# Attention probabilities computed keys-first with a shift found from a product of high parts, in a fused transformer block

**Profile.** One profiled execution on the slowest core, in us unless ns is written; L12 is line 12 of the kernel. 1 busy time (PEld: TensorE's weight loads), 2 busy tenths in 40 slices (PEclk: granted clock), 3 DMA queues, 4 the chain that ended last, 5 costly groups with the idle time before them and its releaser, 6 DMA issues.

```text
span 1121.9 us, 25978 instructions
## 1 busy us (share of the span) xinstructions
PE 902.5 (80%) x9531; PEld 784.2 (70%) x9531; DVE 809.1 (72%) x1688; ACT 827.0 (74%) x2151; POOL 557.2 (50%) x678
## 2 busy tenths in 40 slices
PE   2636657989797979797989889897979797979664
PEld 1525446878686869696878778786869686868552
DVE  1568867878686868777777878787868787776732
ACT  1445645888888788988787878888888878787824
POOL 1254623555564645556454645555647465563211
PEclk9757787999898989899999989899989898999986
DMA  5321101121212212121112122212121221211100
GB/s 135 105 74 29 48 15 44 48 53 48 53 49 58 49 39 62 42 61 41 45 46 55 46 56 49 52 46 57 49 58 48 48 55 43 58 40 35 32 19 10
DMA packets 67165, 56.07 MB, mean 50 GB/s; under 512 B 15896, under 2 KB 65760, under 8 KB 67040
## 3 DMA queue, kind: packets, MB, share of 16 engines
q1 hardware_dynamic: 66128, 53.99, 19.5%
q10 hardware_dynamic: 912, 0.43, 0.2%
HBM read 16.62 MB, written 4.19 MB: 19 GB/s over the span
## 4 chain that ended last, share of the span: by engine, by line
PE 57%; ACT 22%; DVE 8%; issue 8%; POOL 2%; DMA 2%; SPq 1%; ACTq 0%; POOLq 0%; DVEq 0%
PE bank L1077 43%; PE bank L1257 8%; ACT quant L767 5%; ACT pr L703 5%; ACT quant L776 3%; ACT pt_hi L711 2%; PE bank L1208 2%; DVE quant L916 2%; DMA xf<-L_attn_x_in 1%; ACT late L782 1%; ACT stage_r L751 1%; ACT stage_c L746 1%; ACT qraw L742 1%; PE bank L1221 1%; PE bank L1166 1%
## 5 line engine op out<-in xcount | busy, mean ns | idle before, releaser
L703 ACT ACTIVATE pr<-bank,ebias,small 128x256 f32<-128x256 f32 x512 | 284.4, 568 | 37.9 <-DVE ebias L968 37.7
L711 ACT ACTIVATE pt_hi<-bank 128x512 f16<-128x512 f32 x256 | 153.3, 599 | 116.0 <-PE bank L1257 97.8
L965 DVE TENSOR_REDUCE nmax<-bank 128x2 f32<-128x512 f32 x256 | 175.1, 684 | 69.2 <-PE bank L1077 64.8
L1257 PE MATMUL bank<-ident,pr 128*128 128x128 f32 x1024 | 163.1, 287 | 68.4 <-ACT pr L703 68.3
L809 DVE SCALAR_TENSOR_TENSOR pt_lo<-bank,pt_hi 128x512 f16<-128x512 f32 x256 | 173.7, 684 | 28.5 <-ACT pt_hi L711 28.5
L1257 PEld LDWEIGHTS bank<-ident,pr 128*128 128x128 f32 x1024 | 123.7, 147 | 84.2 <-ACT pr L703 78.8
L1077 PE MATMUL bank<-c_hi,pt_hi 128*128 128x64 f16 x1024 | 123.2, 198 | 36.8 <-DVE pt_lo L809 36.8
L609 POOL TENSOR_TENSOR rp<-qraw,trig 128x512 f32<-128x512 f32 x64 | 83.0, 1297 | 133.2 <-ACT qraw L742 125.4
L1077 PE MATMUL bank<-k_hi,q 128*128 128x256 f16 x512 | 117.4, 295 | 21.0 <-ACT pr L703 18.7
L1077 PEld LDWEIGHTS bank<-c_hi,pt_hi 128*128 128x128 f16 x1024 | 98.4, 101 | 44.6 <-DVE pt_lo L809 42.3
L1077 PE MATMUL bank<-c_lo,pt_hi 128*128 128x64 f16 x1024 | 122.9, 198 | 0.0
(11 more groups left out here) (182 smaller groups left out, 2683.5 us busy)
## 6 DMA issues: line engine op xcount, KB each, us to landing
q<-stage_c SPq DMA_DIRECT2D x64, 128.0 KB, 2.5
q<-stage_r SPq DMA_DIRECT2D x256, 32.0 KB, 1.9
late<-stage_c SPq DMA_DIRECT2D x64, 128.0 KB, 2.5
late<-stage_r SPq DMA_DIRECT2D x256, 32.0 KB, 1.9
xb<-L_attn_x_in SPq DMA_DIRECT2D x16, 256.0 KB, 3.2
out<-ob SPq DMA_DIRECT2D x16, 256.0 KB, 2.2
xf<-L_attn_x_in SPq DMA_DIRECT2D x15, 256.0 KB, 2.9
wo_n<-L_attn_w_o_in SPq DMA_DIRECT2D x4, 512.0 KB, 5.0
```

Source lines behind the costliest of these rows:

```text
L703: last = act.activation(pr[h % 2][:, t, :], l_bank[h % 2][:, S * t:S * (t + 1)], ACT.Exp, scale=inv_s, bias=ebias[:, h % 2, t:t + 1], accu ...
L711: act.activation(pt_hi[h % 2][:].rearrange("p k s -> p (k s)"), t_bank[h % 2][:], ACT.Copy, scale=PLIFT).then_inc(pt_hi_ready, 1)
L965: dve.tensor_reduce(nmax[:, h % 2, :, 0], l_bank[h % 2][:].rearrange("p (t s) -> p t s", t=QT), AX.X, ALU.max, negate=True).then_inc(max_f ...
L1257: last = pe.transpose(t_bank[h % 2][:, S * k + P * t:S * k + P * (t + 1)], pr[h % 2][:, t, tok(k)], ident[:])
```

**Timings so far.**

| stretch, us | PE busy | DVE busy | ACT busy | POOL busy | granted clock |
|---|---|---|---|---|---|
| 0 to 100 | 40.03 | 51.74 | 33.75 | 33.81 | 0.74 |
| 100 to 165 | 41.77 | 49.15 | 38.36 | 32.47 | 0.86 |
| 165 to 365 | 171.94 | 150.64 | 157.88 | 100.94 | 0.92 |
| 365 to 565 | 179.86 | 156.85 | 165.40 | 114.71 | 0.95 |
| 565 to 765 | 177.10 | 154.33 | 166.52 | 113.69 | 0.95 |
| 765 to 965 | 176.04 | 152.35 | 162.70 | 107.24 | 0.94 |
| 965 to 1040 | 67.50 | 57.20 | 61.10 | 39.52 | 0.95 |
| 1040 to 1122 | 48.29 | 36.79 | 41.25 | 14.79 | 0.81 |
| whole span | 902.54 | 809.06 | 826.96 | 557.16 | 0.909 |

**Task.**

```python
c_q = _rms(x @ w_q_down.T, q_norm_w)                 # 192
c_kv = _rms(x @ w_kv_down.T, kv_norm_w)              # 64
q_nope, q_rope = heads of c_q; k_rope = rope(x @ w_k_rope.T)
attn = einsum('bhqd,bhkd->bhqk', q, k) * scale       # 16 heads, 256 x 256
attn = softmax(attn, axis=-1)
out = einsum('bhqk,bhkd->bhqd', attn, v) -> w_o
x = x + out
x = x + down(gelu(up(layernorm(x)) + up_bias)) + down_bias
```

**Change tried.**

- The logits of a head are computed with keys on the partitions: the weights are k_hi and k_lo, the queries are the moving operand, 3 products for each half of the keys as before. A fourth product into the same PSUM tile, of `pick` (which selects rows) and `rows` (bf16, 256 wide), adds to every query's column its negated row maximum (as a high and a low bf16 part) and a constant.
- The row maxima are found from a product of the high parts alone, q_hi times k_hi, with queries on the partitions ("M", 2 matmuls for each head, into a bank of their own), reduced on VectorE as before. The maxima of 4 heads are then split ("bias", VectorE), transposed ("B", 2 transposes on PE), and copied into `rows` ("shift", ACT), once for each group of 4 heads, 64 times in all. This runs 4 heads or more ahead of the logits.
- exp is one activation over 128x512, in place in PSUM, without bias and without sums. The 4 transposes of the probabilities, their fp32 copy in SBUF and the second reduction on VectorE are gone. "hi" and "lo" read the logits' bank, which is free for the logits two heads later once "lo" has read it.
- c_hi and c_lo have a 65th column (ones, zeros), so "PV" writes 65 columns for each head, of which the last is the row sum. The values take 2 banks of PSUM; "norm" reads the row sums there.
- The orders of all engines are new. Two more groups of queries of the first batch are made in the prologue, the queries of the next batch are all made a batch ahead, and the last product of the feed-forward ("down") of a batch is done one batch later than before.

```diff
-PLIFT = 2.0 ** 14
+LIFT = 5.53125
+OW = VD // 2 + 1
...
+    ("S", 0, 0), ("M", 4, 0), ("S", 1, 0), ("downA", 0, -2), ("PV", 15, -1), ("down", 0, -2), ("~dnT", 0, 0),
+    ("~dnT", 1, 0), ("~dnT", 2, 0), ("M", 5, 0), ("S", 2, 0), ("xT", 0, 1), ("OT", 0, -1), ("PV", 0, 0),
+    ("M", 6, 0), ("D", 0, 1), ("S", 3, 0), ("OT", 1, -1), ("~dnT", 3, 0), ("M", 7, 0), ("D", 1, 1),
+    ("PV", 1, 0), ("PV", 2, 0), ("OT", 3, -1), ("B", 1, 0), ("S", 4, 0), ("~upB", 0, 0), ("~upB", 1, 0),
+    ("OT", 2, -1), ("~wo", 0, 0), ("cT", 0, 1), ("KT", 0, 1), ("~wo", 1, 0), ("M", 8, 0), ("PV", 3, 0),
+    ("S", 5, 0), ("projA", 0, -1), ("S", 6, 0), ("M", 9, 0), ("~n", 0, 0), ("PV", 4, 0), ("~wo", 2, 0),
...
+    ("M", 0), ("M", 1), ("M", 2), ("M", 3), ("max", 0), ("max", 1), ("max", 2), ("max", 3), ("bias", 0),
+    ("B", 0), ("shift", 0), ("Qr", 1), ("rope", 1), ("wsplit", 3), ("Qc", 1), ("mc", 1), ("rhi", 1), ("rlo", 1),
+    ("mr", 1), ("blocks", 0), ("abs", 0), ("Qr", 2), ("rope", 2), ("Qc", 2), ("mc", 2), ("Qr", 3), ("rhi", 2),
+    ("rlo", 2), ("mr", 2), ("rope", 3), ("Qc", 3), ("mc", 3), ("rhi", 3), ("rlo", 3), ("mr", 3), ("levels", 0),
+    ("levels", 1), ("levels", 2), ("levels", 3), ("levels", 4), ("levels", 5), ("levels", 6), ("ub", 0),
+    ("M", 4), ("M", 5), ("M", 6), ("M", 7), ("max", 4), ("max", 5), ("max", 6), ("max", 7), ("bias", 1),
+    ("B", 1), ("shift", 1),
 ]
...
-        nmax = sb("nmax", [P, 2, QT, 2])
-        ebias = sb("ebias", [P, 2, QT])
-        rsum = sb("rsum", [P, NH, QT])
-        rinv = sb("rinv", [P, NH, QT])
-        pr = [sb(f"pr{i}", [P, QT, S]) for i in range(2)]
+        nmax = sb("nmax", [P, 2, QT, QUAD])
+        nsplit = sb("nsplit", [P, 2, QT, 2 * QUAD], BF16)
+        rows = [sb(f"rows{i}", [P, S], BF16) for i in range(2)]
+        pick = sb("pick", [P, QUAD, P], BF16)
+        picked = sb("picked", [P, 2, QUAD])
+        rinv = sb("rinv", [P, QT, NH])
...
-        bank = [ctx.enter_context(nc.psum_tensor(f"bank{i}", [P, 512], F32)) for i in range(8)]
-        l_bank, t_bank, o_bank, f_bank, b_bank = bank[0:2], bank[2:4], bank[4], bank[5:7], bank[7]
+        def ps(name, size=512):
+            return ctx.enter_context(nc.psum_tensor(name, [P, size], F32))
+
+        l_bank = [ps("bank_l0"), ps("bank_l1")]
+        o_bank = ps("bank_o", 1024)
+        m_bank = ps("bank_m")
+        f_bank = [ps("bank_f0"), ps("bank_f1")]
+        b_bank = ps("bank_b")
+        s_rows = m_bank[0:2 * QUAD, 0:P].bitcast(BF16)
...
+            for i in range(2):
+                pool.memset(rows[i][:], 0.0).then_inc(rows_zeroed, 1)
+                pool.memset(c_hi[i][:, :, KVC:OW], 1.0).then_inc(ones_set, 1)
+                pool.memset(c_lo[i][:, :, KVC:OW], 0.0).then_inc(ones_set, 1)
+            pool.wait_ge(ident_made, 1)
+            pool.tensor_tensor(picked[:, 0, :], ident[:, 0:QUAD], ident[:, QUAD:2 * QUAD],
+                               ALU.add).then_inc(pick_summed, 1)
+            pool.wait_ge(pick_summed, 1)
+            pool.tensor_tensor(picked[:, 1, :], picked[:, 0, :],
+                               ident[:, BLOCK:BLOCK + 1].to_broadcast([P, QUAD]), ALU.add).then_inc(pick_summed, 1)
+            pool.wait_ge(pick_summed, 2)
+            pool.tensor_copy(pick[:], picked[:, 1, :].unsqueeze(2).to_broadcast([P, QUAD, P])).then_inc(picks_made, 1)
...
             def exps(n, h):
-                act.wait_ge(bias_ready, n.at(NH, h + 1))
-                wait(act, probsT_ready, n.at(NH, h - 1))
-                for t in range(QT):
-                    last = act.activation(pr[h % 2][:, t, :], l_bank[h % 2][:, S * t:S * (t + 1)], ACT.Exp,
-                                          scale=inv_s, bias=ebias[:, h % 2, t:t + 1],
-                                          accum_out=rsum[:, h, t:t + 1])
-                last.then_inc(probs_ready, 1)
+                act.wait_ge(logits_ready, n.at(NH, h + 1))
+                act.activation(l_bank[h % 2][:], l_bank[h % 2][:], ACT.Exp, scale=inv_s).then_inc(probs_ready, 1)
 
             def pt_high(n, h):
-                act.wait_ge(probsT_ready, n.at(NH, h + 1))
+                act.wait_ge(probs_ready, n.at(NH, h + 1))
                 wait(act, pv_done, n.at(NH, h - 1))
-                act.activation(pt_hi[h % 2][:].rearrange("p k s -> p (k s)"), t_bank[h % 2][:],
-                               ACT.Copy, scale=PLIFT).then_inc(pt_hi_ready, 1)
+                act.activation(pt_hi[h % 2][:].rearrange("p k s -> p (k s)"), l_bank[h % 2][:],
+                               ACT.Copy).then_inc(pt_hi_ready, 1)
+
+            def place_shift(n, g):
+
+                act.wait_ge(shift_turned, n.at(NQ, g + 1))
+                wait(act, logits_ready, n.at(NH, QUAD * (g - 1)))
+                if n.first() and g < 2:
+                    act.wait_ge(rows_zeroed, g + 1)
+                act.activation(rows[g % 2][0:2 * QUAD, :], s_rows, ACT.Copy).then_inc(shift_placed, 1)
...
+                dve.wait_ge(rows_zeroed, 2)
+                one = slice(BLOCK, BLOCK + 1)
+                for i in range(2):
+                    step(dve.memset(rows[i][one, :], LIFT))
+                    dve.tensor_scalar(rows[i][one, :], rows[i][one, :], s_w[one], UP, ALU.mult,
+                                      ALU.mult).then_inc(rows_set, 1)
...
             def maxes(n, h):
 
-                dve.wait_ge(logits_ready, n.at(NH, h + 1))
-                dve.tensor_reduce(nmax[:, h % 2, :, 0], l_bank[h % 2][:].rearrange("p (t s) -> p t s", t=QT),
+                dve.wait_ge(tops_ready, n.at(NH, h + 1))
+                dve.tensor_reduce(nmax[:, h // QUAD % 2, :, h % QUAD], m_bank[:].rearrange("p (t s) -> p t s", t=QT),
                                   AX.X, ALU.max, negate=True).then_inc(max_found, 1)
-                dve.wait_ge(max_found, n.at(NH, h + 1))
-                dve.tensor_reduce(ebias[:, h % 2, :], nmax[:, h % 2, :, :], AX.X,
-                                  ALU.mult).then_inc(bias_ready, 1)
+
+            def split_shift(n, g):
+
+                dve.wait_ge(max_found, n.at(NH, QUAD * g + QUAD))
+                wait(dve, shift_turned, n.at(NQ, g - 1))
+                m, w = nmax[:, g % 2], nsplit[:, g % 2]
+                dve.tensor_copy(w[:, :, 0:QUAD], m).then_inc(shift_high, 1)
+                dve.wait_ge(shift_high, n.at(NQ, g + 1))
+                dve.tensor_tensor(w[:, :, QUAD:2 * QUAD], m, w[:, :, 0:QUAD],
+                                  ALU.subtract).then_inc(shift_split, 1)
 
             def pt_low(n, h):
                 dve.wait_ge(pt_hi_ready, n.at(NH, h + 1))
-                low(pt_lo[h % 2][:].rearrange("p k s -> p (k s)"), t_bank[h % 2][:],
-                    pt_hi[h % 2][:].rearrange("p k s -> p (k s)"), PLIFT).then_inc(pt_lo_ready, 1)
+                low(pt_lo[h % 2][:].rearrange("p k s -> p (k s)"), l_bank[h % 2][:],
+                    pt_hi[h % 2][:].rearrange("p k s -> p (k s)"), 1.0).then_inc(pt_lo_ready, 1)
 
             def normalise(n, g):
 
@@ -979,17 +1030,20 @@
                 dve.wait_ge(pv_done, n.at(NH, QUAD * g + QUAD))
                 if g == 0 and not n.first():
                     dve.wait_ge(back_filled, n.at(NB_, 4 - NB_))
-                dve.reciprocal(rinv[:, hs, :], rsum[:, hs, :]).then_inc(rinv_ready, 1)
+                o = o_bank[:].rearrange("p (t x) -> p t x", t=QT)[:, :, 0:QUAD * OW].rearrange(
+                    "p t (h c) -> p t h c", h=QUAD)
+                dve.reciprocal(rinv[:, :, hs], o[:, :, :, KVC]).then_inc(rinv_ready, 1)
                 dve.wait_ge(rinv_ready, n.at(NQ, g + 1))
-                dve.tensor_tensor(otok[:, :, hs, :].rearrange("p t h c -> p h t c"),
-                                  o_bank[:].rearrange("p (h t c) -> p h t c", h=QUAD, t=QT),
-                                  rinv[:, hs, :].unsqueeze(3).to_broadcast([P, QUAD, QT, KVC]),
+                dve.tensor_tensor(otok[:, :, hs, :], o[:, :, :, 0:KVC],
+                                  rinv[:, :, hs].unsqueeze(3).to_broadcast([P, QT, QUAD, KVC]),
                                   ALU.mult).then_inc(o_ready, 1)
...
-            def logits(n, h):
+            def free_tops(n, j):
+
+                k = TOPS.index(j) - 1
+                m = n if k >= 0 else n.plus(-1)
+                kind, i = TOPS[k]
+                if m.real() and kind == "M":
+                    pe.wait_ge(max_found, m.at(NH, i + 1))
+                elif m.real():
+                    pe.wait_ge(shift_placed, m.at(NQ, i + 1))
+
+            def tops(n, h):
+
                 if h % QUAD == 0:
-
                     g = h // QUAD
                     pe.wait_ge(qc_moved[g], 32 * (n.const + 1))
                     pe.wait_ge(qr_moved[g], 128 * (n.const + 1))
-                wait(pe, probs_ready, n.at(NH, h - 1))
+                if n.first() and h == 0:
+                    pe.wait_ge(prep_act, prep_count(prep_at["upT", 3]))
+                free_tops(n, ("M", h))
                 p = n.parity
                 for t in range(QT):
```

(102 more changed lines are left out.)

39 lines of the change are left out of this document (16 added, 23 removed), and 28 rows, old and new, of tables (ACT_ORDER, DVE_ORDER, PE_ORDER).

**Outcome.** Slower: a run takes 3.4% more time than it did.

The changed kernel took 1160.22 us, the median of four runs (1158.79 to 1160.92), against 1120.89 us for four runs of the kernel before. The ratio is 1.0345, with a 95% interval of 1.0319 to 1.037: it is slower, where 1058 us were predicted. The profiled execution took 1160.23 us.

A forecast was written before the change was run, and what follows sets the result against it. TensorE was taken to bound the stretch from 165 to 1040 us. The sum was 1122 - 80 + 16 + 5 = 1063 us, taken as 1058 for fewer other gaps, range 1025 to 1090.

The forecast's parts named there:

- On TensorE the trade is nearly neutral: On TensorE each head loses four fp32 transposes (0.43 us) and gains four 256-column matmuls (0.44 us).
- ScalarE is relieved, by about 0.95 us for each head: On ScalarE a head's exp falls from two times 567 + 207 ns to one pass like 598 ns, 256 heads.
- So the waits for exp vanish and half of those for the low split, 80 us over the steady stretch: TensorE's waits from 400 to 800 us shrink by 28.7 + 8 = 36.7 us, or 80 us over 875.
- The turned maxima cost 16 us: On TensorE, 64 rounds of two small transposes add an estimated 0.25 us a round with their waits, 16 us.
- About 5 us of longer prologue: Before the first logits, maxima and more queries come ahead and lengthen the prologue by about 5 us.
- The rival that was named: Maxima's bank and held logits banks cost TensorE 64 us and return half of 80: 1151 us; slower overall given 0.07.

**Why the prediction was wrong.**

The change was forecast to save 64 us and cost 39 by the medians, 36.5 between the two profiled executions. The measured outcome has two causes. The steady batches gained nothing, 58.6 us from store to store before and 58.5 after: TensorE's waits for exp and for the low split fell as forecast, but new waits on the maxima and the shift, 27.5 us in 400, took the place of most of them, and TensorE's own work grew. And the start and the end grew by 36.5 us, of which the first exp takes 22.6, the rest of the first batch 7.4 and the end 6.6. Putting the start's order back, and nothing else, gave 1144.5 us instead of 1160.2, so 16 us are shown to be the start's order.

- **On TensorE the trade is nearly neutral.** Right. From start to start a 128-column fp32 transpose and a 256-column fp16 product both take 0.109 us, so four of one for four of the other change nothing. With each kind of product counted in a batch and multiplied by the median distance from its start to the next, TensorE's work for a batch went from 49.4 to 50.5 us, mostly through the turned maxima and the 65th column.
- **ScalarE is relieved, by about 0.95 us for each head.** Right in kind, more than twice too large in size. The sum added up the lengths of records, 1548 ns for a head's exp, and ScalarE's records overlap. From the start of a head's exp to the start of the next instruction it is 1.09 us before and 0.69 after, 0.40 us less, and ScalarE's busy time fell by 99 us, where 0.95 us for 256 heads would be 243.
- **So the waits for exp vanish and half of those for the low split, 80 us over the steady stretch.** This is the step that failed. The waits by those names did go, 36.8 us in 400, but TensorE's waits in all fell by 9.3 us only, 1.4 us for a batch, and its own work rose by 1.1. The waits lay in one stretch of each batch, where the gelu of the previous batch fills ScalarE (14.7 of 15 us before the change) and much of VectorE, and where TensorE, in its fixed order, needs results that those two make between gelu's passes. Elsewhere TensorE ran with hardly a gap, and there ScalarE's relief buys nothing. A wait named after exp was thus in large part a wait for the stretch, and took another name when exp got short. Runs size it. The kernel before without the row sums (42.5 us less busy time on ScalarE) took 1106.2 us, 16 less. The changed kernel with exp in two passes again (82.7 us more on ScalarE) took 1185.9, 25.6 more. So a microsecond on ScalarE is worth about a third of one, and the 99 us that the change took off it 31 to 37 us, an estimate at that rate. With three of the gelu's passes cut to a sixteenth, the changed kernel took 1124.1 us, 36 less, and the kernel before 1096.2, 27 less. And the changed kernel without the maxima's way in 15 batches still had a wait, now one of 5.76 us ahead of the next logits.
- **The turned maxima cost 16 us.** This too failed, since it had the turning and next to none of the waits for it. The two small transposes take 0.21 us of TensorE a round, near the 0.25 forecast, but the waits on the maxima and the shift are 1.0 us a round (27.5 us for 27 rounds). The whole way of the maxima (products, reduction, split, turn, copy) is worth 37.5 us: without it, but for the first batch, the kernel took 1122.7 us. That figure includes the reduction, which the kernel before had as well. It is of the size of what the lighter exp gave (31 to 37 us), so the steady batches came out even. That the two are each other's price is worked out from separate runs and not shown by a single one.
- **About 5 us of longer prologue.** Sized too small: 22.6 us to the first exp. The prologue's first maxima wait for the first queries to be moved (10.6 us of idle TensorE) and do four round trips through one bank ahead of the second group of queries, and the rotary products of two further groups slow VectorE's quantisation passes. The quantisation ended at 113.0 instead of 91.6 us.
- **Not in the sum at all: the end.** The down product of a batch was moved one batch later. In the steady stretch that costs nothing that shows; after the last heads it takes, with the operation ahead of its store, 4.3 us of the chain, and all four rounds of turning the last heads' output come behind it instead of three. The end grew by 6.6 us. No run put this product back, so its share is read from the chains.
- **The rival that was named** (the maxima's bank and the held logits banks make TensorE wait a microsecond in each of 64 rounds and bring back half of the gain, 1151 us) had the wait right, in kind and in size: 1.0 us a round. Its total came near partly by luck. It had 5 us for the start and nothing for the end, where 36.5 were lost, and made up for that by taking only half of the 80 us off, where the waits for exp and the low split did fall by the whole of it.

What stays open: some 14 us of lag that the first batch keeps with the start's order put back. They appear between the exps of heads 13 and 14, beside the largest task that VectorE has in that stretch, the scale of the output weights. Moving this task behind the batch's low splits moved the lag to the next batch's first exp and changed nothing in the time (1161.2 us, and 1146.5 with the start put back).

**What to carry to other kernels.**

Before a wait is counted as a gain, find when in the round it occurs and what else its engine does there: if all waits crowd into one stretch filled by other work, price the relief by what lies in that stretch and not by the sum of the waits. A small run that lightens the same engine in the old kernel (here: no row sums, 16 us for 42.5) tells the exchange rate before the rewrite. Take what an engine gains from its busy time, or from start to start, and not from the sum of its records, which overlap. In a software pipeline, a task moved a round earlier or later is free in the steady rounds and paid in full at the start or the end, so the start and the drain want terms of their own.

**What the runs showed of the hardware.**

- GpSimd and VectorE slowed each other when both worked from SBUF at length. GpSimd's 128x256 fp32 product took 0.72 us alone and 2.77 us beside the quantisation; the four quantisation passes took 11.85 us instead of 9.27. The Trainium skill ("SBUF — State Buffer", section "SBUF: two separate sides") has the two engines share a port pair that is "an exclusive lock, not a bandwidth split"; by that rule whichever is second waits out the other's instruction. The trace agrees in that both engines gave way, GpSimd much the more: a product took some 2 us longer, about the length of one quantisation pass (9.27 us for four).
- GpSimd's all-reduce over partitions took 0.37 us, but 5.88 us without work stood ahead of it, and 6.99 us ahead of the next elementwise operation; at the next all-reduce it was 5.77 us again (all from the changed kernel):

```profile
184.78 0.37 POOL L566 PARTITION_ALL_REDUCE mx<-mx  x1 [5.88 <-issue]
192.14 1.14 POOL L653 TENSOR_TENSOR stage_r<-rp,stage_r 128x512 f16<-128x512 f32 x1 [6.99 <-issue]
199.05 0.37 POOL L566 PARTITION_ALL_REDUCE mx<-mx  x1 [5.77 <-issue]
```

The Trainium skill ("GPSIMD Engine Reference", section "2.1 Instruction dispatch") gives about 6 us for the first call of a freshly loaded kernel, with no instruction in the profile to show it. The 5.88 us agree with that, and here a gap of this size stood at every change between the two kinds, not at the first alone: 5.8 to 9.7 us ahead of and behind each of the four all-reduces, of which a part can be waiting for operands.
- TensorE's granted clock was 0.84 and 0.86 of full speed over the stretches with waits (577 to 592 us before, 617 to 629 after), and 0.95 or 0.96 over the steady 200 us around them: part of it ran at the lower of its two levels, 1.2 GHz. In the changed kernel the granted clock fell to that level at 623.0 us, after waits of 2.0 and 0.8 us and within one of 1.4, and rose at 626.4, after 2.8 us without a wait. A 256-column product follows its neighbour by 0.11 us at full speed and by 0.21 us there. So a crowd of waits is paid a second time, here with an estimated 1.7 us, half of the 3.4 us at the lower level.
- Exp from PSUM to PSUM over 128x512 has a record of 660 ns. Two halves of it have 448 ns each, with 205 ns more for each accumulator read; but the records overlap, and a head in two halves with its two reads put 82.7 us / 256 = 0.32 us more on ScalarE, not 0.65.
